# A decoder stage reordered at its head and its end, with extra TensorE products on constants

## The edit

- The last block of x1 is stored, and pair 1's rows of it are copied, after the barrier by SyncE and no longer before it by SyncE and ScalarE. The last skip products of GpSimd come two steps sooner.
- TensorE runs ten products on constants at the end of the state space, and 26 small ones (`keep_busy`) between the products of pairs 0 and 1. Their results are not used.
- At the head of the decoder, pair 0's steps come before pair 1's on ScalarE, VectorE and TensorE. Some steps at i = 0 and i = 1 trade places.
- At the end x2 of pair 7 is turned one pair sooner, and x@wo of pair 7 comes behind the last recurrent products.
- x@wo of pairs 3 to 7 stays in PSUM; TensorE adds `base` to them, and for pairs 2 and 3 also the sum with x2 is made by TensorE in PSUM. The last layer norm of seven pairs is ScalarE's (six before).

```diff
@@ state_space, sync
             sp.dma_start(x_rows[LAST:L, 0, 0, :], normed[0][0:TB, :]).then_inc(first_rows[0], 16)
-            store_x1(BLOCKS - 1)
+            sp.wait_ge(normed_done[1], BLOCKS)
@@ gpsimd
-                if s in (14, 15):
+                if s in (12, 13):
@@ scalar
-            for j in range(2):
-                act.dma_start(x_rows[LAST:L, 1, j, :], normed[0][(2 + j) * TB:(3 + j) * TB, :]).then_inc(second_rows, 16)
@@ tensor
+            pe.wait_ge(h_done[0], L)
+            for _ in range(10):
+                pe.matmul(input_ps[0][:, 0:D], ident, const[:, 0:D], start=True, stop=True)
@@ constants
-FINAL = (5, 0, 1, 6, 2, 3, 7, 4)
-BY_POOL = (1, 3)
-BY_ACT = 6
+FINAL = (4, 0, 1, 5, 2, 6, 3, 7)
+BY_POOL = (1, 6)
+BY_PE = (2, 3)
+IN_PSUM = (4, 5, 6, 3, 7)
+BY_ACT = 7
@@ decoder, sync
+            for j in range(2):
+                sp.dma_start(shared.x_rows[LAST:L, 1, j, :], normed[0][(2 + j) * TB:(3 + j) * TB, :]).then_inc(second_rows, 16)
+            for c in range(CH):
+                sp.dma_start(x1[c * CB:(c + 1) * CB, LAST:L, :], normed[c]).then_inc(x1_stored[c], 16)
@@ scalar, head
             x1_columns(0)
-            x1_columns(1)
             self_exponent(0)
             self_columns(0)
+            x1_columns(1)
+            y1_columns(0)
             self_exponent(1)
-            y1_columns(0)
+            cross_exponent(0)
             self_columns(1)
-            cross_exponent(0)
             cross_columns(0)
@@ tensor
+            def keep_busy(n, bank):
+
+                for _ in range(n):
+                    pe.matmul(bank[:, 0:P], const[:, 0:P], const[:, 0:P], start=True, stop=True)
...
             turn_x1(0)
+            keep_busy(2, ff2_ps)
             self_scores(0)
             turn_x1(1)
+            keep_busy(6, ff2_ps)
             self_turn(0)
+            keep_busy(2, ff2_ps)
             self_mix(0)
             self_scores(1)
+            keep_busy(7, ff2_ps)
             turn_y1(0)
+            keep_busy(2, ff2_ps)
+            cross_scores(0)
             self_turn(1)
-            cross_scores(0)
+            keep_busy(5, ff2_ps)
+            cross_turn(0)
             self_mix(1)
-            cross_turn(0)
             cross_mix(0)
             turn_y1(1)
+            keep_busy(2, ff2_ps)
             cross_scores(1)
             turn_y2(0)
+            keep_busy(2, ff2_ps)
             feed_forward_1(0, 0)
             cross_turn(1)
...
+                if r == 5:
+                    output_x(4)
+                if r == PAIRS - 2:
+                    turn_x2(PAIRS - 1)
+                if r >= 0 and r not in (3, 4):
                     output_x(r)
...
             r = PAIRS - 1
-            turn_x2(r)
             gates_x(r, 0)
             gates_c(r, 0)
             gates_x(r, 1)
+            gates_c(r, 1)
             output_x(r)
-            gates_c(r, 1)
+            output_x(3)
...
+            for p in BY_PE:
+                start_sum(p)
             pe.wait_ge(base_done, 1)
-            for p in sorted(wo_ps):
-                for j in range(2):
-                    mm = pe.matmul(wo_ps[p][0:L, j * D:(j + 1) * D], ident_l, base[:, :], start=False, stop=(j == 1))
-                mm.then_inc(base_added, 1)
+            for p in IN_PSUM:
+                add_base_to(p)
+                if p == IN_PSUM[-2]:
+                    end_sum(BY_PE[0])
+            end_sum(BY_PE[1])
@@ vector, head
             attention_moments(0, 0)
+            attention_normalise(0, 0)
             self_softmax(1)
-            attention_normalise(0, 0)
+            cross_largest(0)
             self_inverse(1)
             attention_residual(0, 1)
             attention_moments(0, 1)
-            cross_largest(0)
+            cross_inverse(0)
             attention_normalise(0, 1)
-            cross_inverse(0)
             attention_residual(1, 0)
             attention_moments(1, 0)
+            attention_normalise(1, 0)
             cross_largest(1)
-            attention_normalise(1, 0)
             cross_inverse(1)
```

More of the change, by code:

```diff
@@ L407, in _ @@
                         spread_c(k + 1, 0, c)
-                if s in (14, 15):
+                if s in (12, 13):
                     if k == 2:
                         g.wait_ge(x_rows_in[1], 16)
-                    skip_rows(k, s - 14)
+                    skip_rows(k, s - 12)
             for c in range(CH):
@@ L951, in decoder_and_cell @@
         gate_ps = [pb(f"gate_ps{g}") for g in range(GATES)]
-        wo_ps = {PAIRS - 3: att_ps[0], PAIRS - 2: att_ps[1], PAIRS - 1: ff1_ps[1]}
+        wo_ps = {3: ff2_ps, 4: att_ps[1], 5: att_ps[0], 6: ff1_ps[1], 7: ff1_ps[0]}
         in_sbuf = PAIRS - len(wo_ps)
+        sum_ps = dict(zip(BY_PE, (gate_ps[0], gate_ps[2])))
+        normed = [shared.x_cols.rearrange("p k h n -> p (k h) n")[:, 10 + c] for c in range(CH)]
         first_rows, second_rows, x1_stored = shared.first_rows, shared.second_rows, shared.x1_stored
@@ L985, in decoder_and_cell @@
         fin_offset, fin_normed, fin_normed_dve = sem("fin_offset"), sem("fin_normed"), sem("fin_normed_dve")
-        out_stored = sem("out_stored")
+        fin_sum_pe, out_stored = sem("fin_sum_pe"), sem("out_stored")
         def pair(t, p):
@@ L1007, in wait_rows, with summed @@
                 eng.wait_ge(x1_in[p % 2], 16 * ((p - 4) // 2 + 1))
+        def summed(p, b):
+            return sum_ps[p][0:L, (b % 2) * D:(b % 2 + 1) * D] if p in BY_PE else x2_all[:, b, :]
         def add_tanh(eng, p):
@@ L1094, in _ @@
                 root(2, i)
-                root(3, i)
+                if i:
+                    root(3, i)
                 if p < PAIRS:
@@ L1098, in _ @@
                     add_b2(p)
+                if i == 0:
+                    root(3, i)
             def final_root(n):
@@ L1208, in _ @@
                     y2_columns(1)
+                if i == 1:
+                    relu(i, 3)
+                    copy_x2(r)
                 if p < PAIRS:
                     self_exponent(p)
-                relu(i, 2)
-                relu(i, 3)
+                if i != 1:
+                    relu(i, 2)
+                    relu(i, 3)
                 if p < PAIRS:
                     self_columns(p)
-                if r >= 0:
+                if r > 0:
                     copy_x2(r)
@@ L1225, in _ @@
                     relu(1, 1)
+                    relu(1, 2)
                 if r >= 0:
@@ L1231, in _ @@
                     y2_columns(p)
+                if r == PAIRS - 2:
+                    copy_x2(PAIRS - 1)
                 if r >= 0:
                     gate_tanh(r, 1)
-            copy_x2(PAIRS - 1)
             for j in range(2):
@@ L1240, in _ @@
                 if p in wo_ps:
-                    act.wait_ge(base_added, p - in_sbuf + 1)
+                    act.wait_ge(base_added, IN_PSUM.index(p) + 1)
                     act.activation(dst, wo_ps[p][0:L, :], ACT.Tanh, scale=0.5).then_inc(fin_tanh, 1)
@@ L1248, in _ @@
                 for b in range(2 * FINAL[n], 2 * FINAL[n] + 2):
-                    act.activation(x2_all[:, b, :], x2_all[:, b, :], ACT.Identity, bias=fin_bias[:, b:b + 1],
+                    act.activation(x2_all[:, b, :], summed(FINAL[n], b), ACT.Identity, bias=fin_bias[:, b:b + 1],
                                    scale=fin_rstd[:, b:b + 1]).then_inc(fin_normed, 1)
@@ L1355, in turn_x2 @@
                 pe.wait_ge(x2_done, 2 * (r + 1))
+                if r:
+                    pe.wait_ge(x2_cols_done, r)
                 for hf in range(DH):
@@ L1390, in output_x @@
                 bank = wo_ps.get(r, ff1_ps[1])
+                pe.wait_ge(x2_cols_done, r + 1)
                 if bank is ff1_ps[1]:
                     pe.wait_ge(hidden_done, min(r + 2, PAIRS) * FC)
+                elif bank is ff1_ps[0]:
+                    pe.wait_ge(x2_cols_done, PAIRS)
+                elif bank is ff2_ps:
+                    pe.wait_ge(fed, PAIRS)
                 else:
@@ L1399, in output_x, with add_base_to, start_sum, end_sum @@
                                        start=(j == 0 and hf == 0), stop=(j == 1 and hf == DH - 1 and r < in_sbuf))
-                mm.then_inc(wo_done, 1)
+                if r < in_sbuf:
+                    mm.then_inc(wo_done, 1)
+            def keep_busy(n, bank):
+                for _ in range(n):
+                    pe.matmul(bank[:, 0:P], const[:, 0:P], const[:, 0:P], start=True, stop=True)
+            def add_base_to(p):
+                for j in range(2):
+                    mm = pe.matmul(wo_ps[p][0:L, j * D:(j + 1) * D], ident_l, base[:, :], start=False, stop=(j == 1))
+                mm.then_inc(base_added, 1)
+            def start_sum(p):
+                for j in range(2):
+                    pe.matmul(sum_ps[p][0:L, j * D:(j + 1) * D], ident_l, x2_all[:, 2 * p + j, :], start=(j == 0), stop=False)
+            def end_sum(p):
+                pe.wait_ge(fin_tanh, FINAL.index(p) + 1)
+                for j in range(2):
```

(67 more changed lines are left out.)

## The program it belongs to

```python
x = layernorm(x + state_space(x))                 # x1; 112 steps, 16 batches, width 256
# post-norm decoder layer
y = layernorm(x1 + attention(x1, x1, x1, causal=True))
y = layernorm(y + attention(y, ctx, ctx))          # ctx: 375 rows a batch
y = layernorm(y + relu(y @ w1 + b1) @ w2 + b2)
x2 = layernorm(x1 + y)
# cell: a scan over the 16 batches, 112 x 256 each
def step(c, xt):
    f, i = sigmoid(xt @ wf.T + c @ uf.T + bf), sigmoid(xt @ wi.T + c @ ui.T + bi)
    return f * c + i * tanh(xt @ wc.T + c @ uc.T + bc), None
c, _ = scan(step, c0, x2)
out = layernorm(x2 + tanh(x2 @ wo.T + c @ uo.T + bo))
```

## Baseline

| what | value |
|---|---|
| time, median of 3 (lowest to highest) | 666.38 us (665.57 to 667.67) |
| the profiled execution's own time | 667.42 us |
| its span | 665.6 us |
| busy: TensorE, VectorE, ScalarE, GpSimd | 594.3, 424.2, 385.2, 238.4 us |
| mean granted TensorE clock | 0.946 |
| first TensorE product of the decoder starts at | 325.77 us |
| TensorE busy from 330 to 345 us | 9.82 of 15 us |
| TensorE busy from 390 to 600 us | 206.62 of 210 us |
| TensorE busy from 620 to 640 us | 16.19 of 20 us |
| TensorE's product for `base` (c@uo) starts at | 640.80 us |
| VectorE's last instruction starts at | 661.29 us |

### Its profile

One profiled execution on the slowest core, in us unless ns is written; L12 is line 12 of the kernel. 1 busy time (PEld: TensorE's weight loads), 2 busy tenths in 40 slices (PEclk: granted clock), 3 DMA queues, 4 the chain that ended last, 5 costly groups with the idle time before them and its releaser, 6 DMA issues.

```text
span 665.6 us, 10848 instructions
## 1 busy us (share of the span) xinstructions
PE 594.3 (89%) x3500; PEld 483.0 (73%) x3500; DVE 424.2 (64%) x1373; ACT 385.2 (58%) x1055; POOL 238.4 (36%) x414
## 2 busy tenths in 40 slices
PE   7649999999999999999457979999999999999870
PEld 4337777777777777776345768989899898999850
DVE  4968888888888888887353563546363636043147
ACT  4788999999999999755123232332424242322234
POOL 2326566666666664645101230303030211110014
PEclk9959999999999999999589989999999999999875
DMA  7768160805326083532302303020320000000003
GB/s 254 183 179 192 56 132 9 198 5 139 71 80 131 9 246 79 149 109 64 140 11 93 107 7 101 17 91 3 105 66 29 1 1 1 0 1 1 1 0 111
DMA packets 52368, 52.86 MB, mean 79 GB/s; under 512 B 17320, under 2 KB 48808, under 8 KB 49768
## 3 DMA queue, kind: packets, MB, share of 16 engines
q1 hardware_dynamic: 51816, 51.76, 28.7%
q0 software_dynamic: 400, 0.36, 0.4%
q10 hardware_dynamic: 96, 0.05, 0.0%
HBM read 38.42 MB, written 13.68 MB: 78 GB/s over the span
## 4 chain that ended last, share of the span: by engine, by line
PE 42%; DVE 5%; ACT 1%; POOL 1%; issue 1%; POOLq 0%; DVEq 0%; ACTq 0%
PE ff_ps L1347 8%; PE gate_ps L1377 7%; PE ff_ps L1336 7%; PE gate_ps L1385 6%; PE att_ps L1298 3%; PE att_ps L1314 3%; PE att_ps L1256 2%; PE ff_ps L1398 2%; PE att_ps L1284 1%; PE att_ps L1272 1%; DVE fin_stats L1680 1%; PE att_ps L1306 1%; DVE ln_stats L1540 1%; PE att_ps L1398 1%; ACT gate_t L1177 0%
## 5 line engine op out<-in xcount | busy, mean ns | idle before, releaser
L321 POOL TENSOR_TENSOR scale<-clamped,minus_half 128x1 f32<-128x1 f32 x224 | 120.0, 553 | 114.4 <-DVE clamped L731 114.2
L721 DVE SCALAR_TENSOR_TENSOR x_cols<-decayed,scale,input_ps 128x256 f32<-128x256 f32 x224 | 107.5, 480 | 28.4 <-POOL scale L321 18.1
L554 PE MATMUL y_ps<-x_cols,turned_c 128*128 128x256 f32 x448 | 116.3, 382 | 0.0
L1060 POOL TENSOR_TENSOR ln_rstd<-ln_var,minus_half_b 112x2 f32<-112x2 f32 x32 | 26.1, 816 | 233.8 <-DVE ln_var L1545 233.8
L546 PEld LDWEIGHTS norm_ps<-sumsq,const 128*128 128x128 f32 x448 | 68.2, 190 | 56.8 <-ACT x_cols L463 49.4
L449 ACT ACTIVATE ring<-dt_cols,a_bias,a_scale 128x256 f32<-128x256 f32 x192 | 105.0, 599 | 0.0
L463 ACT ACTIVATE x_cols<-x_cols 128x256 f32<-128x256 f32 x224 | 92.3, 412 | 21.1 <-DVE x_cols L721 20.7
L727 DVE TENSOR_TENSOR decayed<-x_cols,decay_ps 128x256 f32<-128x256 f32 x222 | 92.3, 416 | 0.5 <-issue 0.5
L533 PE MATMUL decay_ps<-const,ring 128*128 128x128 f32 x444 | 89.5, 317 | 1.0 <-DVE decayed L727 0.4
L546 PE MATMUL norm_ps<-sumsq,const 128*128 128x1 f32 x448 | 83.2, 255 | 4.5 <-ACT x_cols L463 2.9
L554 PEld LDWEIGHTS y_ps<-x_cols,turned_c 128*128 128x128 f32 x448 | 78.0, 194 | 5.9
(11 more groups left out here) (188 smaller groups left out, 858.4 us busy)
## 6 DMA issues: line engine op xcount, KB each, us to landing
b_wide<-b_image SPq DMA_DIRECT2D x7, 1024.0 KB, 11.7
v_rows<-v_pieces SPq DMA_DIRECT2D x7, 1024.0 KB, 7.6
ring<-in_ctxT SPq DMA_DIRECT2D x8, 750.0 KB
ring<-in_ctx SPq DMA_DIRECT2D x8, 750.0 KB
v_pieces<-v_all SPq DMA_DIRECT2D x28, 192.0 KB, 2.9
b_image<-v_rows SPq DMA_DIRECT2D x2, 1024.0 KB, 7.0
w<-in_L_xattn_w SPq DMA_DIRECT2D x2, 1024.0 KB, 6.7
gate_w<-in_gateT SPq DMA_DIRECT2D x1, 2048.0 KB, 7.5
```

The source lines that it names most:

```text
L321: g.tensor_tensor(scale[c][:, k % 2, s:s + 1], clamped[c][:, :], minus_half[:, 0:1], ALU.pow)\
L554: pe.matmul(y_ps[c][:, k % 2 * D:(k % 2 + 1) * D], turned_c[:, c, s * P:(s + 1) * P], h[c][T % 2], start=(s == 0), stop=(s == TB - 1)).the ...
L721: dve.scalar_tensor_tensor(out=h[c][T % 2], in0=decayed[c][:, :], scalar=last, in1=input_ps[c][:, 0:D], op0=ALU.mult, op1=ALU.add).then_in ...
```

## Expected

The prediction took the decoder's running loop to be bound by TensorE, with gains at its two ends: 666.4 us less 9 us (head) and 5.5 us (tail) gives 651.9 us, predicted as 652 us, range 646 to 659 us.

## Measured

Faster: a run takes 2.9% less time than it did.

| | before | changed |
|---|---|---|
| time, median of 4 (lowest to highest) | 667.02 us (665.57 to 667.87) | 646.43 us (644.86 to 652.31) |
| ratio, 95% interval | | 0.971 (0.9655 to 0.9765) |
| span of the profiled execution | 665.6 us | 650.5 us |
| its mean granted clock | 0.946 | 0.969 |

The change makes the kernel faster, by 20.6 us in these medians. Later the changed kernel was timed once more, against seven executions of before: 648.49 us against 665.97 us, ratio 0.9734 (0.9683 to 0.9785). The eight executions behind its two medians are spread over 7.5 us: four took 644.9 to 646.1 us, with a mean clock of 0.978, one 647.5 us with 0.973, and three 650.8 to 652.3 us with 0.968 or 0.969. Both profiled ones are among those three, so the trace shows less gain than the medians: 15.1 us of span. A ninth, in neither median, took 647.6 us with 0.973.

A forecast was written before the change was run, and what follows sets the result against it.

The forecast's parts named there:

- The decoder was to begin 1.5 us sooner: Head: with two issues fewer on SyncE and on ScalarE and sooner skip products, the decoder starts 1.5 us sooner.
- The products on constants: Head, 330 to 345 us, clock 0.76: the added products should hold the clock and save about 3 us.
- Pair 0 first: Head: ScalarE waits 7.14 us before pair 0's cross exponent; treating pair 0 first should save about 4.5 us.
- Head in all: Sooner decoder, held clock and pair 0 first together give about 9 us at the head.
- Turning x2 sooner: Tail, last pair's gate products: no 1.72 us wait and no fallen clock, saving 3 us.
- x@wo behind the last recurrent products: Tail: x@wo products of 1.89 us move from ahead of the last recurrent products to behind them, saving 1.5 us.
- the tail: End of the kernel: 5.5 us in all, allowing for base added to five pairs and two long x@wo sets.
- The final part: Last part of the tail: VectorE loses some sums, saving about 1.5 us.
- time won at the head reaches the end: Decoder's loop: bound by TensorE once running, so time won at its head should reach the end; no separate size.

## Afterwards

### Why the prediction was right in its sum and off in its terms

The forecast was 652 us, in a range of 646 to 659 us, and faster. The measured time, 646.43 us (648.49 us when timed again), lies just inside the lower end of that range; two of the first four executions, 644.86 and 645.41 us, lie below it. The gain was larger than the 14.5 us forecast: 20.6 us in the first medians, 17.5 us in the second. The 15.1 us by which the two profiled spans differ are near the forecast, but the profiled execution was one of the long ones, and the terms behind the sum were off in both directions.

The main cause of the measured outcome is shorter waits of TensorE at the two ends of the decoder. At the head it is mostly the order. With pair 0 first and with none of the products on constants, the way from the decoder's first product to its first feed-forward product took 25.3 us, against 32.6 us before. With the old order put back, and ten more small products to hold the clock, the kernel took 654.1 us instead of 648.5 us. At the end, with the old tail put back alone, it took 656.2 us (two executions near 652 us, two near 660 us). The tail is thus worth about 7.7 us of the 17.5 us of that comparison, give or take some us, and the head and the loop the rest.

Point by point:

- The decoder was to begin 1.5 us sooner, by two DMA issues fewer on SyncE and ScalarE and earlier skip products. Measured 1.35 us in the first profile and 2.2 us in the second (325.77 us before, 324.42 and 323.56 us). The difference is in the ten products on constants ahead of the barrier, which the prediction doubted: in the first profile the clock fell inside them, they took 6.02 us and ended at 322.88 us, and the barrier waited for them. In the second they took 4.56 us, and the decoder began as soon after SyncE's last DMA issue as in a kernel without them.
- The products on constants were to hold the clock and save about 3 us. This step failed. The clock did rise, to 1.00 from 0.76 between 330 and 345 us. But a kernel without any of these products reached the first feed-forward product at 348.36 us, where the one with them needed until 348.44 us. The stretches at half clock of the old order lay behind long waits. With pair 0 first these waits are short, the clock is lost less, and holding it gives 1.25 us, which the later barrier takes back where the clock falls inside the ten. The saving was priced on the old order's rows, where it is indeed 3.8 us (32.6 us before, 28.8 us with the old order, the products and the smaller changes of the head); two remedies for the same waits do not add up.
- Pair 0 first saves 4.5 us. Undersized for the same reason: it saved 7.3 us without the products (with the smaller changes of the head in it), since part of the clock came with it, and 4.8 us on top of the products. The 7.14 us that ScalarE waited before pair 0's cross exponent became 1.13 us. Head in all: 9 us forecast, 9.9 us measured, so the two errors cancelled.
- Turning x2 sooner saves 3 us. Measured 3.3 us: the wait of 1.72 us is gone and the gate products take 2.97 us and not 4.56.
- x@wo behind the last recurrent products saves 1.5 us, and 0.5 us was taken off the tail because two sets are longer than the wait that they fill and `base` is added to five pairs. Up to c@uo the tail gave 4.1 us in all, so beside the 3.3 us this left 0.8 us.
- The final part 1.5 us shorter. Measured 2.0 us. The forecast had only the sums that VectorE no longer makes; at least part came from the clock: TensorE came into it with full clock, and adding `base` to the first two pairs took 1.89 us and not 3.75. How much the sums gave was not tried apart.
- Not in the sum at all: the set of x@wo of pair 3 leaves the loop, where TensorE is the bound, for a wait at the end. That is 1.7 us by the traces, and with it the tail came to 7.8 us by the traces, not 5.5.
- Also not in the sum: the clock at the first pairs of the loop. The prediction held that time won at the head reaches the end, as the loop is bound by TensorE. In the profiled executions some of it did not: before, the clock fell once there, behind a wait of 3.36 us; in the changed kernel it fell twice, and with the work of the loop as before (the old tail put back) the way from the first feed-forward product to pair 6's gates was 2.7 us longer than before. A kernel with these waits filled was 4.7 us shorter from the first feed-forward product to pair 6's gates. The shorter executions of the changed kernel have a mean clock of 0.978 against 0.969, so I put most of the 7 us between its executions down to such falls, and with them the part of the gain that the 15.1 us of the spans lack; that is inferred, as no short one was profiled.

The clock of TensorE has two levels here, 1.00 and 0.50 in the rows (2.4 and 1.2 GHz): the same self-attention mix took 1.08 us at one and 2.05 us at the other. The Trainium skill, in "TensorE: Matmul & The Clock Gate", section "What's actually happening", says the same, that the slow level is the default and activity releases it, and adds that the monitor does not start over with the kernel, so the point of change varies from run to run. The traces fit this: after 2.74 and 2.75 us of work in the same 4 us, the clock was 0.57 in one profile of the changed kernel and 1.00 in the other, and the same ten products took 6.02 us in one and 4.56 us in the other.

What stays open: where the executions of 648 to 649 us lost the clock once the loop's waits were filled, and whether the 2.9 us between the medians with and without products are more than spread, as the heads of their profiled executions end together. Where the clock held in the ten products the head ended 1.3 us sooner (347.06 us, in a kernel with the old order inside the loop), which could be part of it. The moved DMA issues and the earlier skip products were not tried apart.

### What to carry to other kernels

Where a wait is long enough that the clock falls behind it, price the cure of the wait and the products that hold the clock together, not as a sum: here holding the clock was worth 3.8 us with the old order and 1.25 us with the new one, and ten products that stood ahead of a barrier took 1.33 us back in the profile in which the clock fell inside them. Work that must be done anyway is the better filler: a set of x@wo moved from the bound loop into a wait at the end gave 1.7 us. When a kernel's executions spread by 1%, look at each one's mean clock before reading a change of a few us from one profile.

### What the runs showed of the hardware

The clock fell behind waits that I had taken for harmless: around 390 us in the changed kernel the longest wait of TensorE was 1.71 us (1.66 of 4 us busy between 388 and 392 us), and the 24 instructions of gate products behind it took 5.46 us, against 2.97 us at full clock elsewhere. A single wait of 3.35 us, in the kernel with the old order put back inside the loop, cost no more in all. The clock could also fall or hold behind the same waits: the last wait of TensorE before the ten products ahead of the barrier was 0.37 us in both profiles of the changed kernel, and the ten took 6.02 us in one and 4.56 us in the other. And an execution is not one number even on one core: the same kernel had spans from 643.1 us with a mean clock of 0.978 to 650.5 us with 0.969.
